# A masked softmax in which TensorE adds the mask to the scores and VectorE only takes the row maximum

### What does this kernel compute?

```python
# L1_xattn: N_HEADS, N_KV_HEADS, HEAD_DIM = 16, 8, 128;  mask_BxS2_bf1 is (8, 256), all true
q = (text_hidden @ Wq).reshape(B, T_text, N_HEADS, HEAD_DIM).transpose(0, 2, 1, 3)
k = (vision_tokens @ Wk)...   # 8 heads, each used by 2 query heads
v = (vision_tokens @ Wv)...
scores = jnp.einsum('bhtd,bhsd->bhts', q, k) / scale
mask = vision_mask[:, None, None, :]
scores = jnp.where(mask, scores, -jnp.inf)
attn = jax.nn.softmax(scores, axis=-1)
attn = jnp.nan_to_num(attn, nan=0.0)
out = jnp.einsum('bhts,bhsd->bhtd', attn, v)
return out.transpose(0, 2, 1, 3).reshape(B, T_text, N_HEADS * HEAD_DIM) @ Wo
# and after it: x = _layernorm(x + out)
```

### What does the change do?

TensorE adds the mask to the scores in PSUM: after the six matmuls of a head it does one more, of a 128x128 tile of ones with `hide_rows` (row 0 holds 0 or -1e30, the other rows 0) over both tiles of rows, 512 columns. VectorE takes the maximum of both tiles of rows in one instruction and writes nothing else. ScalarE reads the scores for its exponential from PSUM instead of SBUF, and TensorE may overwrite a bank of scores only when ScalarE has read it. The queries now have the positive scale. The mask is loaded to one partition instead of 128; VectorE fills `hide_rows` and the ones ahead of all its other work in this part, and TensorE, ScalarE and GpSimd wait for that at their start.

```diff
--- before.py
+++ after.py
@@ -24,7 +24,6 @@
 KC = C // P
 EPS = 1e-5
 MASKED = -1e30
-BIG = 3e38
 
 
 class Names:
@@ -1943,10 +1942,11 @@
         s_mean = sc.sb("s_mean", [P, 3], F32)
         logs = sc.sb("logs", [P, 2, 3], F32)
         seen_col8 = sc.sb("seen_col8", [P, B * NT], U8)
-        seen_rows8 = sc.sb("seen_rows8", [P, B * N], U8)
+        seen_row8 = sc.sb("seen_row8", [1, B * N], U8)
         seen_col = sc.sb("seen_col", [P, B * NT], F32)
         seen_now = sc.sb("seen_now", [P, NT], F32)
         hide_rows = sc.sb("hide_rows", [P, B * N], BF16)
+        ones_b = sc.sb("ones_b", [P, P], BF16)
         up = Scope(nc, "c1", G.a1_at)
         prob = up.sb("prob", [P, NPB, NT, N], F32)
         larger = sc.sb("larger", [P, 2, 1024], F16)
@@ -1997,8 +1997,7 @@
         with nc.Block() as block:
             @block.sync
             def _(sp):
-                sp.dma_start(seen_rows8[:, :], W["seen"].rearrange("(a b) n -> a (b n)", a=1).broadcast_to([P, B * N]))\
-                    .then_inc(landed, 16)
+                sp.dma_start(seen_row8[0:1, :], W["seen"].rearrange("(a b) n -> a (b n)", a=1)).then_inc(landed, 16)
                 sp.dma_start(seen_col8[:, :], W["seen_cols"]).then_inc(landed, 16)
                 feed.fetch(sp, len(feed.items))
                 after(sp, s.pr_ready, B - 1, NPR)
@@ -2012,7 +2011,7 @@
 
             @block.gpsimd
             def _(pool):
-                pool.wait_ge(masks_ready, 1)
+                pool.wait_ge(masks_ready, 4)
 
                 def see(b):
                     after(pool, s.pr_lo, b, 0)
@@ -2039,6 +2038,7 @@
                         last = pe.transpose(out, src, G.ident[:, :])
                     last.then_inc(s.t_ready.handle, 1)
 
+                pe.wait_ge(masks_ready, 4)
                 turn_x(pe, 0, s, G, G.psS)
                 for b in range(B):
                     ctx_at = bass.ds(b * N, N)
@@ -2078,13 +2078,15 @@
 
                     def scores(h):
                         if h >= NS:
-                            after(pe, s.m_ready, b, h - NS + 1)
+                            after(pe, s.e_ready, b, h - NS + 1)
                         S, hk = SB[h % NS], h // 2
                         for n in range(NT):
                             out = S[:, n * N:(n + 1) * N]
-                            last = three(pe, out, qT[0][:, h, n * P:(n + 1) * P], qT[1][:, h, n * P:(n + 1) * P],
-                                         kT[0][:, hk, :], kT[1][:, hk, :], n == 0, True)
-                        last.then_inc(s.s_ready.handle, 1)
+                            three(pe, out, qT[0][:, h, n * P:(n + 1) * P], qT[1][:, h, n * P:(n + 1) * P],
+                                  kT[0][:, hk, :], kT[1][:, hk, :], n == 0, False)
+                        hidden = hide_rows[:, ctx_at].rearrange("p (a m) -> p a m", a=1).broadcast_to([P, NT, N])
+                        pe.matmul(S[:, :].rearrange("p (n m) -> p n m", n=NT), ones_b[:, :], hidden, start=False,
+                                  stop=True, skip_group_check=True).then_inc(s.s_ready.handle, 1)
 
                     def turn_p(h):
                         T = G.psT[h % 2]
@@ -2122,13 +2124,14 @@
                         if 3 <= i < H + 3:
                             pv(i - 3)
                         if i == H + 2:
-                            after(pe, s.m_ready, b, H)
+                            after(pe, s.e_ready, b, H)
                             turn_x(pe, b + 1, s, G, G.psS)
                         if i >= 5:
                             project(i - 5)
 
             @block.scalar
             def _(act):
+                act.wait_ge(masks_ready, 4)
                 x_high(act, 0, s, xT, G.psS)
                 for b in range(B):
                     after(act, s.seen_ready, b, 1)
@@ -2143,7 +2146,7 @@
                             last = act.mul(v[0][:, n, cc * E:(cc + 1) * E], out, seen_now[:, n:n + 1])
                         else:
                             j = i - NK - NV
-                            last = act.mul(qT[0][:, 2 * j:2 * j + 2, :], two, -SCALE)
+                            last = act.mul(qT[0][:, 2 * j:2 * j + 2, :], two, SCALE)
                         last.then_inc(s.pr_hi.handle, 1)
                         if b == 0 and i % 2:
                             feed.high(act, 1)
@@ -2156,9 +2159,11 @@
 
                     def expo(h):
                         after(act, s.m_ready, b, h + 1)
-                        r = h % NPB
+                        if h >= NPB:
+                            after(act, s.t_ready, b, h - NPB + 1)
+                        S, r = SB[h % NS], h % NPB
                         for n in range(NT):
-                            last = act.activation(prob[:, r, n, :], prob[:, r, n, :], ACT.Exp, scale=-1.0,
+                            last = act.activation(prob[:, r, n, :], S[:, n * N:(n + 1) * N], ACT.Exp,
                                                   bias=negmax[:, r, n:n + 1], accum_out=sums[:, r, n:n + 1])
                         last.then_inc(s.e_ready.handle, 1)
 
@@ -2187,7 +2192,13 @@
             @block.vector
             def _(dve):
                 dve.wait_ge(landed, 32)
+                dve.memset(hide_rows[:, :], 0.0).then_inc(masks_ready, 1)
                 dve.tensor_copy(seen_col[:, 0:B * NT], seen_col8[:, :]).then_inc(masks_ready, 1)
+                dve.wait_ge(masks_ready, 2)
+                dve.tensor_scalar(hide_rows[0:1, :], seen_row8[:, :], -1.0, -MASKED, ALU.add, ALU.mult)\
+                    .then_inc(masks_ready, 1)
+                dve.memset(ones_b[:, :], 1.0).then_inc(masks_ready, 1)
+                dve.wait_ge(masks_ready, 4)
                 made = [0]
 
                 def then(ins):
@@ -2196,9 +2207,6 @@
                     dve.wait_ge(w_step, made[0])
 
                 x_low(dve, 0, s, xT, G.psS)
-                dve.tensor_scalar(hide_rows[:, :], seen_rows8[:, :], -1.0, MASKED, ALU.add, ALU.mult)\
-                    .then_inc(masks_ready, 1)
-                dve.wait_ge(masks_ready, 2)
                 for b in range(B):
                     steps = Steps(dve, s.chain, b)
                     after(dve, s.seen_ready, b, 1)
@@ -2217,7 +2225,7 @@
                         else:
                             j = i - NK - NV
                             at = (slice(None), slice(2 * j, 2 * j + 2), slice(None))
-                            last = dve.scalar_tensor_tensor(qT[1][at], two, -SCALE, qT[0][at], ALU.mult, ALU.subtract)
+                            last = dve.scalar_tensor_tensor(qT[1][at], two, SCALE, qT[0][at], ALU.mult, ALU.subtract)
                         last.then_inc(s.pr_lo.handle, 1)
                         if b == 0 and i % 2:
                             feed.low(dve, 1)
@@ -2231,12 +2239,9 @@
                     def rowmax(h):
                         after(dve, s.s_ready, b, h + 1)
                         if h >= NPB:
-                            after(dve, s.t_ready, b, h - NPB + 1)
-                        r, hide = h % NPB, hide_rows[:, b * N:(b + 1) * N]
-                        for n in range(NT):
-                            last = dve.tensor_tensor_reduce(prob[:, r, n, :], SB[h % NS][:, n * N:(n + 1) * N], hide,
-                                                            1.0, BIG, ALU.add, ALU.min, negmax[:, r, n:n + 1])
-                        last.then_inc(s.m_ready.handle, 1)
+                            after(dve, s.e_ready, b, h - NPB + 1)
+                        dve.tensor_reduce(negmax[:, h % NPB, :], SB[h % NS][:, :].rearrange("p (n m) -> p n m", n=NT),
+                                          X_AXIS, ALU.max, negate=True).then_inc(s.m_ready.handle, 1)
 
                     def invert(h):
                         after(dve, s.e_ready, b, h + 1)
```

### What does the profiler show before the change?

The page is one execution under the profiler, slowest core; times in us unless marked ns, Lnnn a source line. Parts: engine busy times, 40 slices in busy tenths (PEclk is TensorE's granted clock), DMA queues, the critical chain, the costliest instruction groups (busy, mean ns, idle before and its releaser), DMA issues. The chain is left out here.

```text
span 3244.0 us, 64425 instructions
## 1 busy us (share of the span) xinstructions
PE 2827.4 (87%) x24738; PEld 2004.9 (62%) x24738; DVE 2104.0 (65%) x4863; ACT 1773.2 (55%) x3844; POOL 1431.7 (44%) x1539
## 2 busy tenths in 40 slices
PE   5999999967888887999999878989999999975786
PEld 3666666635666665777777656667666676652343
DVE  6677777667777776655555557766555555555896
ACT  4555555546878884333333267755444444454885
POOL 3444444435878884544454425551111112213563
PEclk8999999988989997999999989999999999987998
DMA  5000000010000012000000011002000110022000
GB/s 174 24 1 2 1 1 1 1 43 1 2 2 2 2 47 93 27 8 8 1 1 1 1 56 34 21 2 75 24 30 31 36 40 1 1 78 72 14 20 27
DMA packets 47124, 81.75 MB, mean 25 GB/s; under 512 B 5730, under 2 KB 15972, under 8 KB 46692
## 3 DMA queue, kind: packets, MB, share of 16 engines
q1 hardware_dynamic: 46820, 77.64, 7.2%
HBM read 73.44 MB, written 4.19 MB: 24 GB/s over the span
## 5 line engine op out<-in xcount | busy, mean ns | idle before, releaser
L1144 POOL TENSOR_TENSOR c_pT<-c_prob,c_pT 128x512 f16<-128x512 f32 x256 | 296.2, 1172 | 100.9 <-ACT c_pT L1094 98.5
L2027 POOL TENSOR_TENSOR c_prob<-c_prob,c_inv 128x512 f32<-128x512 f32 x128 | 133.1, 1042 | 302.1 <-DVE c_inv L2245 302.1
L789 DVE SCALAR_TENSOR_TENSOR a_pT<-psT,a_kvh_t,a_pT 128x256 f16<-128x256 f32 (+1 forms) x256 | 94.6, 411 | 169.0 <-ACT a_pT L695 169.0
L1421 DVE TENSOR_REDUCE c_peak<-psS 128x2 f32<-128x512 f32 x256 | 170.7, 684 | 36.6 <-PE psS L1247 34.0
L1144 POOL TENSOR_TENSOR a_pT<-a_prob,a_pT 128x384 f16<-128x384 f32 x128 | 120.8, 950 | 157.9 <-ACT a_pT L1094 157.2
L1337 ACT ACTIVATE c_prob<-psT 128x512 f32<-128x512 f32 x256 | 154.8, 605 | 62.2 <-PE psT L1266 41.6
L1094 ACT CAST c_pT<-c_prob 128x512 f16<-128x512 f32 x256 | 158.6, 620 | 0.0
L2161 ACT ACTIVATE c_prob<-c_prob,c_negmax 128x256 f32<-128x256 f32 x256 | 127.8, 501 | 55.2 <-DVE c_negmax L2237 54.2
L488 POOL TENSOR_TENSOR a_q_rot<-a_q_cos,a_q_sin 128x512 f32<-128x512 f32 x64 | 87.9, 1373 | 155.8 <-DVE a_q_sin L808 155.8
L507 POOL TENSOR_TENSOR a_prob<-a_prob,a_inv 128x128 f32<-128x128 f32 x128 | 52.4, 410 | 220.3 <-DVE a_inv L782 220.3
L1677 POOL TENSOR_TENSOR f_ch<-f_h,f_c 128x256 f32<-128x256 f32 x88 | 76.2, 866 | 142.6 <-DVE f_h L1894 142.4
(11 more groups left out here) (629 smaller groups left out, 11369.4 us busy)
## 6 DMA issues: line engine op xcount, KB each, us to landing
c_feed<-in_L_ffn_w1T SPq DMA_DIRECT2D x16, 512.0 KB, 3.6
c_feed<-in_L_ffn_w2T SPq DMA_DIRECT2D x16, 512.0 KB, 3.5
x_all<-in_x SPq DMA_DIRECT2D x8, 512.0 KB, 7.3
a_ring<-in_L_attn_WqT SPq DMA_DIRECT2D x8, 512.0 KB, 5.6
a_ring<-in_L_attn_WoutT SPq DMA_DIRECT2D x8, 512.0 KB, 4.2
a_feed<-in_L_xattn_Wq SPq DMA_DIRECT2D x8, 512.0 KB, 3.7
c_feed<-in_L_xattn_Wo SPq DMA_DIRECT2D x8, 512.0 KB, 4.0
c_feed<-in_L_ffn_w3T SPq DMA_DIRECT2D x8, 512.0 KB, 3.6
```

Source lines behind the costliest of these rows:

```text
L789: last = dve.scalar_tensor_tensor(pT[1][:, r, m, m * P:N], T[:, m * N + m * P:(m + 1) * N], kvh_t[:, b % 2, m, H + h:H + h + 1], pT[0][:, ...
L1144: pool.tensor_tensor(pT[1][:, c % NPH, :], prob[:, c % NPX, :], pT[0][:, c % NPH, :], ALU.subtract)\
L1421: dve.tensor_reduce(peak[:, h, :], S, X_AXIS, ALU.max).then_inc(s.m_done, 1)
L2027: pool.tensor_tensor(prob[:, h % NPB, :, :], prob[:, h % NPB, :, :], inv[:, h % NPB, :].rearrange("p (n a) -> p n a", a=1).broadcast_to([P ...
```

### What were the times without the change?

| | before |
|---|---|
| time, median of 3 runs | 3249.05 us (3245.8 to 3253.77) |
| time of the profiled execution | 3245.8 us |
| its span | 3244.0 us |
| mean granted TensorE clock, share of full speed | 0.954 |
| PE busy | 2827.4 us (87%) |
| DVE busy | 2104.0 us (65%) |
| ACT busy | 1773.2 us (55%) |
| POOL busy | 1431.7 us (44%) |

### What was expected?

The prediction took TensorE as the limit in the loop of heads, except in the first turns, which wait for the chain through other engines. It summed 17 + 1.5 + 5 = 23 us to 3272 us, between 3261 and 3282.

### Faster or slower?

New time over old: 1.0051, so slower.

The changed kernel takes 3263.02 us (median of 7 runs, 3255.96 to 3268.54) against 3248.65 us for the kernel before (7 runs): a ratio of 1.0051, 95% interval 1.0039 to 1.0063, or some 13 to 20 us more; the two medians are 14.4 us apart. Over all its 24 runs on record the changed kernel has a median of 3265.02 us, which is 11.7 us, a ratio of 1.0036, above those 25. So the ratios of the experiments are to be held against 1.0036 rather than 1.0051. The profiled executions have spans of 3262.2 and 3244.0 us.

A forecast was written before the change was run, and what follows sets the result against it.

The forecast's parts named there:

- The price of one matmul: Loop of heads: each added 512-column matmul costs TensorE 0.215 us, fully exposed in the gapless turns, about 10 of 16.
- The first turns hide all but one matmul of it: First turns, up to turn 5: the added matmul fits into TensorE's idle time, except for the first head of a pass.
- The seven passes, 17 us forecast: Seven passes: 11 exposed matmuls x 0.215 = 2.4 us for each pass, 17 us in all.
- The last pass, +1.5 us forecast: Eighth pass, which also prepares feed-forward weights on VectorE and ScalarE: 1.5 us more.
- the work taken from VectorE: Row maximum: two instructions of 418 ns against one of about 684, 0.15 us a head off an engine with slack.
- The exponential keeps its size: ScalarE's exponential of each head: its size stays the same with the change.
- The start, 5 us: Start of the part: TensorE turns x at about 2198.3 instead of 2191.88; of 6.4 us some 5 reach the end.
- The later release of the score banks: Score banks: the later release fits, since a bank is wanted again about two turns after its scores.
- The main mechanism: Loop of heads: TensorE is the limit, so one more 512-column matmul a head is fully exposed in gapless turns.

The follow-up runs named there:

- those 25: 25 later runs of the kernel before, unchanged, against which the runs of the experiments are set: median 3253.34 us.

### Why was the prediction right, and where its terms were off?

**The cause.** The kernel is slower because TensorE, which has no gap in 10 of the 16 heads of a pass, was given one more matmul of 512 columns a head; that made the gapless stretches 12.6 us longer in the traces. A late start adds 5.1 us, and 3.3 us come back in the first turns and in the last pass. The kernel before with nothing but that matmul added took 1.0028 of its time (1.0011 to 1.0045), and its gapless stretches became 12.8 us longer. The changed kernel without the matmul took 0.9972 (0.9959 to 0.9985) of the time of the kernel before, and its changed part is 17.7 us shorter than with the matmul. That the changed part became 14.3 us longer with the matmul alone, and 14.4 us with the whole change, is chance: the matmul alone has no late start, and it makes the last pass 1.5 us longer where the whole change makes it 2.0 us shorter. From the first to the last output-projection matmul of pass 5 it was 42.06 us before, 44.22 us with the change, 44.23 us with the matmul alone and 42.06 us with the change less the matmul.

**The price of one matmul: right.** It was read from the starts of neighbouring matmuls of the same width as 0.215 us, and measured 2.16 us for ten.
**The first turns hide all but one matmul of it: right, though its size moved with the rest.** Until the output projection joins, TensorE waits for probabilities. The matmul alone adds 0.22 us there, in those passes whose clock stayed at 2.4 GHz (11.75 to 11.97 us), not one for each of the five or six heads. With the whole change it is 11.82 us. The changed kernel without the matmul takes 11.38 us there, so the shorter work of VectorE and ScalarE gives back 0.37 us of a chain that sets these turns, and beside it the matmul costs 0.44 us, two heads' worth and not one. Together they leave 0.07 us a pass, where 0.215 us was forecast.

**The seven passes, 17 us forecast: 11.3 us.** The forecast counted eleven matmuls in full for each pass but the last, and so took the gapless turns as free of other waits. Pass 5 bore it out (2.16 us), but in passes 1 to 4 VectorE also sums weights for the next part (six sums of 1.2 us in each of them, none in passes 0, 5 and 6), and there TensorE had waited a little in every second turn. Windows from the first to the last output-projection matmul of pass 3, before and then after:

```profile
2508.83:2552.04 43.21, 42.85 (x294) 28.78 (x292) 30.42 (x90) 24.17 (x73) 12.47 (x12) 1.00 0.22 74
```
```profile
2523.21:2567.95 44.74, 44.44 (x304) 30.45 (x302) 30.07 (x58) 22.89 (x73) 12.49 (x12) 1.00 0.22 72
```

Against pass 5, pass 3 took 1.15 us more before and 0.52 us more after. Aligned with pass 5, the trace of before shows some 0.6 us lost in small steps, 0.09 us at every second turn, and 0.5 to 0.6 us more at the last transposes; after, only that last loss is left. So 0.6 us of each of four passes was a wait, and it is hidden by a longer turn of TensorE (0.58 us left with the matmul alone) as well as by a shorter row maximum (0.52 us left with the matmul taken out). The first turns of the seven passes, for which 1.5 us more were forecast, became 1.3 us shorter. In two passes of the profile of before TensorE's clock had dropped there, for 1.5 us in all, and after it did not (below); without those drops they would be 0.3 us longer, as the shorter chain takes back most of what the matmul adds.

**The last pass, +1.5 us forecast: -2.0 us.** Here the sign was wrong. The prediction called the work taken from VectorE worthless, as VectorE has slack; in this pass VectorE and ScalarE also prepare the next part's weights, TensorE waits about 2 us in every second turn, and the chain through the two sets the pace. Two heads in it took 9.94 us before and 9.64 us after. Timeline of that chain before, with the wait of TensorE and VectorE's row maximum to the end of ScalarE's exponentials, and then after:

```profile
2891.33 0.66 PE L2039 MATMUL psT<-ident,c_prob 128*128 128x128 f32 x4 [1.96 <-POOL c_prob L2027]
...
2893.81 0.42 DVE L2237 CUSTOM_DVE_ANT_0 c_prob<-psS,c_hide_rows 128x256 f32<-128x256 f32 x1
...
2894.16 0.42 DVE L2237 CUSTOM_DVE_ANT_0 c_prob<-psS,c_hide_rows 128x256 f32<-128x256 f32 x1
...
2894.62 0.51 ACT L2161 ACTIVATE c_prob<-c_prob,c_negmax 128x256 f32<-128x256 f32 x1 [2.01 <-DVE c_negmax L2237]
...
2895.62 0.35 ACT L2174 CAST c_qT<-psO 128x256 f16<-128x256 f32 x1
```
```profile
2914.17 0.69 DVE L2243 TENSOR_REDUCE c_negmax<-psS 128x2 f32<-128x512 f32 x1
...
2914.89 0.47 ACT L2166 ACTIVATE c_prob<-psS,c_negmax 128x256 f32<-128x256 f32 x1 [1.87 <-DVE c_negmax L2243]
...
2915.81 0.37 ACT L2179 CAST c_qT<-psO 128x256 f16<-128x256 f32 x1
```

The row maximum reaches the exponential in 0.72 us instead of 0.81 (0.09 us less and not the 0.15 us of the forecast, which added up the durations of two instructions that start 0.35 us apart), and the exponentials take 0.92 us instead of 1.00: 0.17 us a head, less 0.02 us for a copy that became longer, so 0.3 us for two heads. With the matmul taken out of the changed kernel the pass takes 85.4 us against 87.7 us before, so the gain is that of VectorE and ScalarE. TensorE's clock differs too in this pass, but doesn't set its time: the kernel before (mean granted clock 0.86) and the one with the late release alone (0.84) both took 87.7 us, the changed kernel (0.92) and the one with its mask filled later (0.94) both 85.7 us. The matmul alone added 1.5 us to this pass, to the unchanged VectorE and ScalarE, but 0.3 us beside the lighter ones. It left the pace at 9.94 us for two heads; 1.0 us of the 1.5 us came ahead of the first output projection (22.74 to 23.78 us), where ScalarE had 36 instructions instead of 35, 15.75 us of work for 14.71. Whether that is the cause was not tested.

**"The exponential keeps its size": slightly wrong.** Its mean went from 501 to 475 ns (the median from 496 to 475), and the read of its accumulator from 188 to 202 ns. The Trainium skill's page "VectorE: DVE Perf Modes", section "The TRN2 errata — SBUF-src ops pay a fixed extra latency per instruction", gives ScalarE a fixed part of 224 cycles from SBUF and 172 from PSUM at 1.2 GHz, which would be an estimate of 43 ns; the direction agrees, and the traces give 26 ns.

**The start, 5 us: the number right, by luck.** From the last tile of the part before to the first scores it took 38.9 us before and 43.9 us after. With the mask filled behind the split of x, and every instruction kept, it took 39.9 us. The forecast had TensorE's first transposes of x 6.4 us late and 1.4 us of that absorbed later on. They were 4.5 us late: VectorE's wait for the mask ended 5.3 us after that last tile, where it had been 7.2 us before. And nothing was absorbed: from the first transpose to the first scores it took 35.7 us before and 36.2 us after, 0.6 us more, as TensorE's clock stayed at 1.2 GHz for 4.8 us from there and not for 3.7 us. The two errors cancel.

**The later release of the score banks: right to leave out, but not free of waits.** Alone it gave 0.9999 (0.9989 to 1.0009). The forecast said that a bank is wanted again about two turns later; at the third head of each pass TensorE did wait for the exponential, 11.6 us in eight waits, and the time stayed since what follows was waiting for GpSimd.

In sum 23 us were forecast, for 14.4 us in the trace of the part and 13 to 20 us in the times (11.7 us against the 25 later runs of the kernel before). The main mechanism was right, and the time of 3263.02 us lies 2 us inside the lower bound of the forecast, 3261 us. Two terms of the sum were too large because the waits of the four passes that sum weights and the pace of the last pass were not read by themselves, and the third held by luck.

### What carries over to other kernels?

In the gapless turns here the work moved to the busy engine cost its full time, and what it took from an engine with slack was worth nothing; both were true to 0.01 us in a pass without other waits. But do the sum stretch by stretch: the same kernel had passes in which the relieved engines set the pace, and there the same change gained 2.0 us. When constants are set up ahead of everything else and other engines wait for them, ask who needs them first: 4 of the 5 us at the start came back by order alone. And when two runs give the same total, compare them stretch by stretch as well: 14.3 and 14.4 us were made up of different parts here.

### What else the runs showed

In the first turns of some passes TensorE's clock fell to 1.2 GHz, in the kernel before as well. Windows from the first scores to the first output-projection matmul of passes 1 and 2 of the kernel before, and one inside pass 2:

```profile
2316.61:2328.35 11.74, 8.65 (x70) 6.76 (x71) 7.43 (x32) 7.83 (x26) 4.30 (x5) 1.00 0.01 1
2406.36:2419.08 12.72, 9.93 (x70) 8.04 (x71) 7.44 (x32) 7.87 (x26) 4.30 (x5) 0.87 0.00 1
...
2411.00:2414.00 3.00, 3.00 (x16) 2.44 (x15) 1.52 (x6) 1.86 (x6) 0.65 (x2) 0.50 0.00 0
```

The work is the same and starts alike; in pass 2 the clock is 0.50 for about 3 us, matmuls of 256 columns start 0.21 us apart instead of 0.11, and the stretch takes 1.0 us longer. What TensorE had done before was the same in both passes, waits of 1.4, 0.2 and 1.6 us among its matmuls. The clock fell like this in 2 of passes 0 to 6 before, and in 3 with the late release alone; in none with the change, with its matmul taken out, with its mask filled later or with the matmul alone. Whether that is the doing of those kernels or chance, one profile of each can't tell. It is 1.5 us of the profiled execution of the kernel before, and so part of why the loss in its trace is under the forecast.

At the start of the part the clock is at 1.2 GHz too, after TensorE had run no matmul for 6.5 us (11.0 us where it waits for the mask), and how long it stays there differs. Windows of 3.7 us from the first transpose and of the 2.1 us behind it, in the kernel before and then in the same kernel with the late release alone, unchanged up to there:

```profile
2191.88:2195.58 3.70, 3.70 (x18) 3.08 (x19) 0.00 (x0) 1.17 (x2) 0.00 (x0) 0.50 0.51 102
2195.58:2197.68 2.10, 2.10 (x21) 1.88 (x20) 1.82 (x4) 0.86 (x2) 0.18 (x1) 1.00 1.03 383
```
```profile
2192.71:2196.41 3.70, 3.70 (x18) 3.08 (x19) 0.16 (x2) 1.17 (x2) 0.00 (x0) 0.50 0.42 128
2196.41:2198.51 2.10, 2.10 (x12) 1.48 (x11) 2.10 (x4) 0.59 (x1) 0.18 (x1) 0.50 1.02 393
```

In the six profiles the low clock lasted for 3.7 us (before, and with the matmul alone), 4.8 us (the change), 5.8 us (mask filled later) and 6.0 us (late release alone, and the change without its matmul). The last matmul of the k projection starts 7.8 us after the first transpose in the shortest case and 8.9 us after it in the longest. With the late release alone the wait of 6.5 us and the instructions up to there are those of the kernel before, so 1.1 us at the start of the part is the clock's, and not what the kernel does there.
